# Last normalisation: row means from kept statistics and a two-column product, in place of VectorE's sum over features

## The diff under test

VectorE's sum over the 64 features (L1535) goes. The sum of the new `h` is made of two parts. The mean of the old `h` (which already holds `xn`, whose mean is taken as zero) was computed for the normalisation before this one; a small copy on VectorE keeps it for each of the 16 chunks (`hmean`, 128x4). The sum of the soft output comes from TensorE: behind the two transposes of a chunk stand two products of the same `yT` slices with a 128x2 matrix of ones for each half of the partitions (`halves`), in float32, into spare columns of the same bank. One small VectorE instruction multiplies the kept mean by 64 and adds the product, ahead of the addition to `h`.

```diff
+        hmean = sb("hmean", [P, CHUNKS, CT])
+        halves = sb("halves", [P, 2])
...
             dve.wait_ge(s_const, 16)
+            v.tensor_reduce(halves[:, :], ident.rearrange("p (a d) -> p a d", a=2), AX.X, ALU.add).then_inc(halves_made, 1)
...
                 c = n % CHUNKS
                 dve.wait_ge(ln_step, ln_base(n) + LN_STEPS[2])
+                v.tensor_copy(hmean[:, c, :], mv[:, n % 4, :, 0]).then_inc(mean_kept, 1)
...
-                hc = tiles_of(h, ck)
-                v.tensor_tensor(hc, hc, bank_of(ck, "back", "y")[:, 0:256].rearrange("p (t d) -> p t d", t=CT), ALU.add
-                                ).then_inc(dve_emptied, 1)
+                hc, y = tiles_of(h, ck), bank_of(ck, "back", "y")
+                v.scalar_tensor_tensor(out=rsum[:, n % 4, 0, :], in0=hmean[:, c, :], scalar=float(D), in1=y[:, 256:256 + CT],
+                                       op0=ALU.mult, op1=ALU.add).then_inc(d_sum, 1)
+                v.tensor_tensor(hc, hc, y[:, 0:256].rearrange("p (t d) -> p t d", t=CT), ALU.add).then_inc(dve_emptied, 1)
                 ring.wait_emptied(dve, ck, "back", "y")
-                v.tensor_reduce(rsum[:, n % 4, 0, :], hc, AX.X, ALU.add).then_inc(d_sum, 1)
                 dve.wait_ge(d_sum, c + 1)
...
             dve.wait_ge(hx_added, CHUNKS)
+            dve.wait_ge(mean_kept, CHUNKS)
...
                 for th in (0, 1):
-                    last = nc.tensor.transpose(bank_of(ck, "back", "y")[:, P * th:P * th + P], yT[:, c % 2, P * th:P * th + P],
-                                               ident)
+                    nc.tensor.transpose(bank_of(ck, "back", "y")[:, P * th:P * th + P], yT[:, c % 2, P * th:P * th + P], ident)
+                for th in (0, 1):
+                    last = fmm(bank_of(ck, "back", "y")[:, 256 + 2 * th:258 + 2 * th], yT[:, c % 2, P * th:P * th + P],
+                               halves[:, :])
                 last.then_inc(ring_full, 1)
...
+            pe.wait_ge(halves_made, 1)
             bn_back(0)
```

More of the change, by code:

```diff
@@ L478, in vit_tower @@
         bn_var, bn_root, bn_coef = sem("bn_var"), sem("bn_root"), sem("bn_coef")
+        halves_made, mean_kept = sem("halves_made"), sem("mean_kept")
         y_ready, d_sum, d_centred, d_squared, d_var = (sem("y_ready"), sem("dense_sum"), sem("dense_centred"),
```

## The program it belongs to

```python
def _layernorm(x, axis=-1, eps=1e-05):
    m = jnp.mean(x, axis=axis, keepdims=True)
    v = jnp.var(x, axis=axis, keepdims=True)
    return (x - m) / jnp.sqrt(v + eps)
...
    # softmax attention on xn = _layernorm(h): h1 = attn @ Wl + bl
    mean = jnp.mean(h1, axis=(0, 1))
    var = jnp.mean((h1 - mean) ** 2, axis=(0, 1))
    y = jax.nn.relu((h1 - mean) * jax.lax.rsqrt(var + BN_EPS) * gamma + beta)
    h = h + (y + xn)
    # dense block
    x = _layernorm(h)
    feat = jnp.mean(x, axis=0)
    w = jax.nn.softmax(feat @ Wr + br, axis=-1)
```

## Baseline

| | |
|---|---|
| median of 3 runs | 605.24 us |
| the profiled execution's own time | 607.84 us |
| its span in the trace | 606.1 us |
| TensorE matmul busy | 534.3 us (88%) |
| VectorE busy | 379.8 us (63%) |
| ScalarE busy | 371.0 us (61%) |
| GpSimd busy | 285.7 us (47%) |
| mean granted TensorE clock | 0.893 |
| the stage of the last normalisation | about 452 to 498 us of the span |

### Profiler output for the unedited kernel

How to read it: one execution, slowest core, us unless ns; L and a number is a source line. 1 busy time by engine, 2 the same in 40 slices (tenths; PEclk the granted TensorE clock), 3 DMA queues, 4 the chain that set the end, 5 groups by cost and what they waited for, 6 DMA issues and landing times.

```text
span 606.1 us, 14459 instructions
## 1 busy us (share of the span) xinstructions
PE 534.3 (88%) x5359; PEld 301.5 (50%) x5359; DVE 379.8 (63%) x1100; ACT 371.0 (61%) x730; POOL 285.7 (47%) x491
## 2 busy tenths in 40 slices
PE   3968597988999999889998999969947888999996
PEld 1635474656777777224333443447834553333332
DVE  2375447467556767347788666787868845565654
ACT  2145435855888887986665776647846653545451
POOL 9362632332555566385667677772217754200000
PEclk9985556979999999889999999989986568999999
DMA  9963112000000021033152343100000000010101
GB/s 190 189 161 83 36 36 53 2 1 3 3 3 2 3 80 69 1 127 104 58 172 92 94 160 125 62 1 3 4 1 1 1 2 0 18 27 18 28 18 36
DMA packets 45718, 31.30 MB, mean 52 GB/s; under 512 B 34160, under 2 KB 35920, under 8 KB 45648
## 3 DMA queue, kind: packets, MB, share of 16 engines
q1 hardware_dynamic: 44592, 29.68, 18.3%
q0 software_dynamic: 1056, 0.68, 0.6%
HBM read 25.90 MB, written 4.46 MB: 50 GB/s over the span
## 4 chain that ended last, share of the span: by engine, by line
PE 62%; DVE 13%; POOL 11%; ACT 6%; issue 5%; SPq 1%; DMA 1%; DVEq 0%; POOLq 0%; ACTq 0%
PE bank L1631 56%; POOL late L770 4%; POOL rstd L663 3%; DVE xn L1279 3%; ACT xn L879 2%; POOL xcat L739 2%; PE bank L1749 2%; DVE late L1425 2%; PE bank L1769 1%; PE bank L2143 1%; ACT arena L964 1%; DVE xn L1540 1%; DMA x32all<-in_L_attn_Wo_dram 1%; ACT x16all L843 1%; POOL h L775 1%
## 5 line engine op out<-in xcount | busy, mean ns | idle before, releaser
L1631 PE MATMUL bank<-x16all,whi 128*128 128x512 f16 (+1 forms) x320 | 110.7, 377 | 3.2 <-ACT arena L964 2.1
L1631 PE MATMUL bank<-x16all,wlo 128*128 128x512 f16 (+1 forms) x320 | 109.6, 373 | 0.0
L964 ACT ACTIVATE arena<-bank,b1c,wscale 128x512 f32<-128x512 f32 x128 | 90.7, 783 | 11.7 <-PE bank L1631 11.6
L739 POOL TENSOR_TENSOR xcat<-xn,xcat 128x256 f16<-128x256 f32 x64 | 43.3, 681 | 99.3 <-ACT xcat L843 99.2
L770 POOL TENSOR_TENSOR late<-late 128x512 f32<-128x512 f32 x48 | 60.9, 1270 | 45.1 <-DVE late L1425 44.9
L843 ACT ACTIVATE x16all<-bank 128x512 f16<-128x512 f16 (+1 forms) x64 | 38.5, 601 | 62.9 <-PE bank L1749 32.3
L1631 PE MATMUL bank<-arena,w 128*64 128x512 f32 x256 | 64.4, 617 | 3.6 <-DVE late L1425 3.6
L1306 DVE COPY arena<-bank 128x512 f32<-128x512 f32 x80 | 52.7, 687 | 23.5 <-PE bank L1631 23.1
L663 POOL TENSOR_TENSOR rstd<-rstd,minus_half 128x4 f32<-128x4 f32 (+1 forms) x62 | 64.4, 1039 | 4.9
L1425 DVE SCALAR_TENSOR_TENSOR late<-bank,cols,stage 128x512 f32<-128x512 f32 x64 | 46.2, 737 | 25.7 <-issue 14.9
L1631 PEld LDWEIGHTS bank<-x16all,whi 128*128 128x128 f16 (+1 forms) x320 | 29.1, 102 | 65.8 <-ACT arena L964 25.3
(11 more groups left out here) (240 smaller groups left out, 993.9 us busy)
## 6 DMA issues: line engine op xcount, KB each, us to landing
stage<-expert_weights SPq DMA_DIRECT2D x128, 128.0 KB, 2.9
stage<-in_x_dram SPq DMA_DIRECT2D x8, 576.0 KB, 7.3
tokens<-late SPq DMA_DIRECT2D x8, 256.0 KB, 2.2
h<-tokens SPq DMA_DIRECT2D x8, 256.0 KB, 3.0
out_dram<-h SPq DMA_DIRECT2D x16, 128.0 KB, 2.0
arena<-in_L_ffn_W_dram SPq DMA_DIRECT2D x2, 256.0 KB
x32all<-in_L_attn_Wo_dram SPq DMA_DIRECT2D x2, 128.0 KB, 5.4
w<-in_L_ffn_W_dram POOLq DMA_DIRECT2D x1, 256.0 KB, 8.6
```

What stands on the lines that cost most here:

```text
L739: nc.gpsimd.tensor_tensor(xcat[:, n % 4, :, D:2 * D], xn[:, :, n % 4, 0, :], xcat[:, n % 4, :, 0:D], ALU.subtract).then_inc(n_split, 1)
L964: nc.scalar.activation(gbuf[:, ck.u, e, :], bank_of(ck, "up", f"e{e}")[:, :], ACT.Gelu, bias=b1c[:, e:e + 1], scale=scale_of(wscale, "W1") ...
L1631: return mm(out, lhsT, rhs, start=start, stop=stop)
```

## Timing with the edit

Run time went up by 0.97%.

| | before | after |
|---|---|---|
| median of 6 runs each | 605.62 us | 611.29 us |
| range | 603.10 to 607.68 | 608.63 to 614.21 |
| ratio, 95% interval | | 1.0097 [1.0055, 1.0139] |
| the profiled execution's own time, and span | 607.84, 606.1 us | 609.68, 607.9 us |
| coefficients ready (L1524; after, L1529) to `feat` read (L1574; L1580) | 47.38 us | 50.43 us |

The account below looks back on a forecast made before the run. The prediction took TensorE, not VectorE, to bound the stage's steady part once the products are in. Plus 3.5 (TensorE), minus 3 (clock), plus 0.5 (copies) made it 1 us slower, 606.2 us, range 601.5 to 609.0.

Parts of the forecast that it names:

- VectorE's sum was worth nothing: From the fifth chunk on, VectorE's 0.42 us sum precedes a 0.78 us wait; removing it lengthens the wait and moves nothing.
- the first chunks come to nothing: First chunks, still on a latency chain, win 0.3 us each on VectorE and lose as much on TensorE: nothing.
- TensorE is the engine that pays: Steady part: with the products TensorE needs 5.8 us for two chunks against 5.15, plus 3.5 us over about 5.5 pairs.
- the clock would give back 3 us: Without pauses TensorE's clock may rise in this stage, giving back some 0.8 us a pair; partly counted, minus 3 us.
- the copies cost half a microsecond: Sixteen copies on VectorE, at most 0.14 us each and partly covered by TensorE, add 0.5 us.

## Looking back

### Why the prediction was wrong

The prediction was 606.2 us, 1 us slower, with a range of 601.5 to 609.0. The median came at 611.29 us beside 605.62 us for the kernel before, a ratio of 1.0097, and of 1.0082 in a second set of runs.

**The main cause.** The two products that make the soft output's row sums take 0.71 us of TensorE in each chunk of the last normalisation, where it had about 0.5 us to spare at its lower clock. TensorE then runs without a pause at 2.76 us a chunk, where the kernel before took 2.58 at that clock, and the clock stays at 1.2 GHz all the same. With the products alone added to the kernel before, the time went from 607.87 to 613.72 us, 0.9% slower, about as much as the whole change (1.0%). With all of the change but the products, and so without the soft output's part of the mean, it was not slower: a ratio of 0.996 over seven of its ten runs, 0.999 by the means of all ten.

**That VectorE's sum was worth nothing: right in the steady part, which it was said of.** The prediction read from the 0.78 us wait for the feature product that, from the fifth chunk on, the sum of 0.42 us stands in front of a wait. With the products taken out of the change, the wait grew to 1.16 us, the centring between, which had none before, waited 0.5 us, and a pair of chunks took 5.15 us as before. VectorE's busy share said 63%, and the sum had 16 instructions there; neither told what one of them was worth.

**That the first chunks come to nothing: wrong by 0.6 us.** The prediction had them win 0.3 us each on VectorE and lose as much on TensorE. From the coefficients to the fifth centring it was 10.39 us before, 9.68 without the sum and without products, 11.68 with the products and the sum, and 10.96 in the changed kernel. The removed sum won 0.7 us over the four, and the products lost 1.3.

**That TensorE is the engine that pays: right, in two wrong sizes that nearly cancel.** The forecast was 2.4 us of old work and 0.5 us of products a chunk, 2.9 together, and 3.5 us more for the steady part. The trace after has 2.05 and 0.71, 2.76 together, and the steady part took 2.5 us more, 30.36 in place of 27.87. About 0.5 of these are a spell at the full clock that the trace of the kernel before has in this stage and the changed kernel has not. The old work was taken from the ends of records, which overlap the next start; from start to start the transposes cost 0.49 us and not 0.69. The turn looked as if it followed the transposes without a gap, but it waited for GpSimd, whose low part ended at 468.79 us with the turn at 468.85, 0.3 us beyond what TensorE needed. The product was priced like a record of the feature product, 0.14 us, whose weights have 64 columns; here the weights are 128 columns wide, and four records take 0.85 us, 0.21 each. With every product made twice, a chunk took 3.62 us, so the second pair cost the full 0.86. What looks like a small miss counts: 2.9 us is 0.32 above the 2.58 of the kernel before at this clock, and 2.76 is 0.18 above it.

The Trainium skill, "TensorE: Matmul & The Clock Gate", section "LDWEIGHTS (loading the stationary operand)", says that a weight load goes by the number of its columns and not by its rows. The traces agree on the columns: beside 64 moving columns at the same clock, a record with 128 columns of weights took 0.19 us and one with 64 took 0.13. No run here changes the number of rows. In size the records, 0.18 to 0.21 us each in float32, are above the 107 ns that the page's formula gives for 128 columns (an estimate).

**That the clock would give back 3 us: wrong, and this is the step that failed.** The prediction argued that a TensorE without pauses may get the full clock, because a stretch of the kernel before in which it was never idle had a mean of 0.76. In the changed kernel TensorE was never idle for some 30 us and was granted 0.50 throughout; likewise with the products alone and with the products twice. The stretch taken as a model held products of 512 moving columns, while the steady part has none of these, and has four weight loads of 128 columns for two moving columns each in every chunk. The prediction also took the whole stage before as 0.50 from one stretch of 6 us: two others, with TensorE busy 4.57 and 4.80 of 6 us, were granted 0.60 and 0.68, so the clock had been up for a while in stretches with pauses. Without the credit the prediction's own sum is 3.5 plus 0.5, 4 us and 609.2 us, which would still have been 2 us short of the median.

The same page of the Trainium skill, section "Why this matters for your kernels", advises to keep TensorE continuously busy to reach the full clock. The trace differs: 6.00 us busy of 6 in each of five stretches at 0.50, and the measurement decides. What did bring the clock up was the same number of products with 64 moving columns: it rose to 0.97 and then 1.00 from 464 us on, a chunk took 2.15 us with GpSimd as the bound, and the kernel took 605.12 us beside 607.80 for the one before and 612.66 for the changed one. At that clock a pair of chunks took 4.30 us in place of 5.15, 0.85 less. The prediction gave 0.8 us a pair to such a clock, from a turn and a feature product at half their time; the number came out, but GpSimd set it, so it was luck in part. The kernel with 64 columns sums over two tiles and so computes other means; it shows that a faster stage exists at the full clock, not a kernel to use.

**That the copies cost half a microsecond: not contradicted.** The prediction put a copy at 0.14 us at most. The shortest took 0.16, and in the expert stage one showed as 1.2 us, as it took over the wait that the first scaling had there; the stage kept 8.70 us a chunk. Alone the copies measured 0.26% slower (0.02 to 0.50%), with no place in the trace to show for it.

**What stays open.** The medians differ by 4.9 to 5.7 us and the stage by 3.05. From the coefficients to the end the traces of the changed kernel are 4.4 us longer than the one before, of which 1.35 lie behind the stage, where the clock came back later; a kernel without the products showed 1.4 us there, and one with every product made twice showed none. What decides it is open. Both traces of the changed kernel are of executions below its median. A trace of the kernel with the products alone, at its median, is 6.2 us longer than the one before: 3.8 in the stage, 1.2 behind it, and 1.2 ahead of it, where the kernel with only the copies is as late.

### What to carry to other kernels

Before moving a reduction to TensorE, take from the stage's own rows, start to start, how much TensorE has to spare a chunk at the clock that it is granted there; a product with two moving columns isn't small, as its time goes with the width of its weights, here 0.18 to 0.21 us for each float32 record of 128 columns. An instruction that ends ahead of a wait on the same engine is worth nothing, however many of them there are, but read the first chunks by themselves: here the same sum was worth nothing in the steady part and 0.7 us in the four chunks before it. Don't credit a clock rise to a denser stream of small products without a row of such a stream at the full clock.

### What the runs showed of the hardware

- A busy TensorE need not be granted its full clock: 30 us without a pause at 0.50 with 128x128 weights and two moving columns, four records a chunk, among its work; with 64 moving columns in the same places it was granted 1.00, and its busy time fell to 5.18 us of 6. The kernel before was granted 0.68 in six microseconds in which it was busy for 4.80.
- Doing more was faster: 64 columns of ones in place of two took the kernel from 612.66 to 605.12 us, though with other sums.
- A float32 record beside 64 moving columns took 0.19 us with 128 columns of weights and 0.13 with 64, at 1.2 GHz.
- A copy of 128x4 elements on VectorE took 0.16 us at the least and 1.22 us where it began beside a 1.27 us addition on GpSimd (here the changed kernel); the four scalings behind it were then 0.97 us together, where they had been 1.91 with the first of them waiting.

```profile
357.12 1.22 DVE L1278 COPY hmean<-mv 128x4 f32<-128x4 f32 x1
358.25 0.97 DVE L1284 TENSOR_SCALAR xn<-h,mv,rstd 128x64 f32<-128x64 f32 x4
```
